# The last three stages of a five-stage tower as one program per engine, with an expert softmax taken by a power on GpSimd

### Which function is being tuned?

```python
def reference(...):
    h = _L0_tok_ref(x, ...)                         # mixture of experts over 1280 inputs
    h = h + _L0_attn_ref(_layernorm(h), ...)        # 16 heads of 32, causal
    h = h + _L0_ffn_ref(_layernorm(h), ...)         # "mem"
    h = h + _L1_attn_ref(_layernorm(h), ...)        # "at1"
    h = h + _L1_ffn_ref(_layernorm(h), ...)         # "ter"
    return h

def _L0_ffn_ref(hidden_states, W_q, keys, down_embed, up_embed, gate_w, up_w, down_w):
    ...                                             # top 8 of 64 x 64 keys for each token: scores, indices
    de = down_embed[indices]
    ue = up_embed[indices]
    ew = jnp.einsum('nh,nkh->nk', x, de)
    ew = jax.nn.silu(ew) * jax.nn.softmax(scores, axis=-1)
    experts_states = jnp.einsum('nk,nkh->nh', ew, ue)
    mlp = jax.nn.silu(x @ gate_w) * (x @ up_w) @ down_w      # 512 -> 2048 -> 512
    return mlp + experts_states

def _L1_attn_ref(X, Wq, Wk, Wv, Wo):                # 16 heads of 64, 8 of keys and values
    ...                                             # projections, rotary embedding of q and k
    att = SOFTCAP * jnp.tanh(q @ k.T * scale / SOFTCAP)
    ...                                             # causal softmax, times v
    return y @ Wo

def _L1_ffn_ref(x, w1, w2, w3):                     # 512 -> 1408 -> 512
    # each weight is first rounded to -1, 0 or 1 (by its mean absolute value)
    hidden = jax.nn.sigmoid(x @ q(w1).T) * (x @ q(w2).T)
    return hidden @ q(w3).T
```

### What was edited?

The three stages become parts whose engine programs run one after the other in a single block, with no barrier between them; all tiles are placed by hand in one map of SBUF, and the 8 PSUM banks are shared. `early` hooks put steps of the next stage among the last units of its forerunner. In the last 9 of the 64 mem units stand at1's norm of four tiles, their turning, and the load and split of its first two weight pieces; its other four pieces follow in new places. In the last 13 of the 70 at1 slots stand ter's norm and turning of block 0 and the rounding of all 11 chunks of W1, while GpSimd rounds W2 from the moment at1's last input projection is done; W3's loads start when at1's last output product is done. ter's later norms on GpSimd all stand behind its 11 chunks of W2. The exponentials of the expert softmax are taken as e to the power of x on GpSimd ahead of each tile's gathers, and their sum by a reduction on VectorE; before, ScalarE took them with Exp and its accumulator.

```diff
...
-    EXP_AT = {3 * i + 3: i for i in range(TILES)}
...
+    def sync(sp, early):
+        for dst, src in ((wq_raw, "w_ret"), (keys[:], "keys"), (steps[:], "steps")):
+            sp.dma_start(dst, a[src]).then_inc(small_in, 16)
+        for n in range(N):
+            if n >= 2:
+                sp.wait_ge(w_ready, n - 1)
+            sp.dma_start(raw[:, n % 2, :], a["w_mlp"][n % UM]).then_inc(raw_loaded[n % 2], 16)
+            early(sp, n)
...
+        for q in range(DUOS):
+            if q % RING == 0:
+                i = q // RING
+                pool.wait_ge(below_ready, i + 1)
+                if i >= 4:
+                    pool.wait_ge(share_step, i - 3)
+                pool.tensor_tensor(expo[:, i % 4, :], base_e[:], below[:, i % 4, :], ALU.pow).then_inc(expo_ready, 1)
+            fetch(q)
...
-                def exponentials(i):
-                    act.wait_ge(below_ready, i + 1)
-                    nc.scalar.activation(expo[:, i % 4, :], below[:, i % 4, :], ACT.Exp,
-                                         accum_out=expo_sum[:, i % 4:i % 4 + 1]).then_inc(expo_ready, 1)
...
+        def shares(i):
+            dve.wait_ge(expo_ready, i + 1)
+            dve.tensor_reduce(expo_sum[:, i % 4:i % 4 + 1], expo[:, i % 4, :], AX.X, ALU.add).then_inc(share_sum, 1)
+            dve.wait_ge(share_sum, 2 * i + 1)
+            dve.reciprocal(expo_sum[:, i % 4:i % 4 + 1], expo_sum[:, i % 4:i % 4 + 1]).then_inc(share_sum, 1)
+            dve.wait_ge(share_sum, 2 * i + 2)
+            if i >= 4:
+                dve.wait_ge(coef_ready, RING * (i - 3))
+            dve.tensor_scalar(share[:, i % 4, :], expo[:, i % 4, :], expo_sum[:, i % 4:i % 4 + 1], None,
+                              ALU.mult).then_inc(share_step, 1)
...
+    turn = [x.rearrange("p (k n) -> p k n", k=DC) for x in bank[0:2]]
+    mm, out_ps, o_ps = bank[2:4], bank[4], bank[7][:, 0:4 * (HD + 1)].rearrange("p (j d) -> p j d", j=4)
...
+    def split_high(act, n):
+        if n < 4:
+            act.wait_ge(raw_loaded[n % 2], 16 * (n // 2 + 1))
+        else:
+            act.wait_ge(landed, 16 * (n - 3))
+        if n == 2:
+            act.wait_ge(mem.unit_used, mem.units)
+        nc.scalar.activation(w[n][:, 0, :], source(n), ACT.Copy).then_inc(w_high, 1)
...
+    def early_sync(sp, n):
+        if n == mem.units - 5:
+            sp.wait_ge(mem.summed, mem.sums)
+            sp.wait_ge(mem.turned, mem.turned_all)
+            for piece in range(2):
+                sp.dma_start(raw[:, piece, :], a["w_at1"][piece]).then_inc(raw_loaded[piece], 16)
+    def early_act(act, n):
+        i = n - (mem.units - 9)
+        if i in (1, 5):
+            split_high(act, i // 5)
+        if 3 <= i < 3 + LEAD:
+            high(act, i - 3)
+    def early_dve(dve, n):
+        i = n - (mem.units - 9)
+        if i == 0:
+            stats(dve, range(0, LEAD))
+        if i in (2, 6):
+            split_low(dve, i // 6)
+        if i == 2:
+            normalise(dve, 0)
+            normalise(dve, 1)
+        if 3 <= i < 3 + LEAD:
+            low(dve, i - 3)
+        if i in (3, 4):
+            normalise(dve, i - 1)
+    def early_pe(pe, n):
+        i = n - (mem.units - 9)
+        if 3 <= i < 3 + LEAD:
+            turn_to(pe, i - 3)
+    def sync(sp):
+        for n in range(2, 4):
+            sp.wait_ge(w_ready, n - 1)
+            sp.dma_start(raw[:, n % 2, :], a["w_at1"][n]).then_inc(raw_loaded[n % 2], 16)
+        sp.wait_ge(mem.hid_ready, mem.units)
+        for dst, src in ((cos, "cos"), (sin, "sin"), (mask, "maskT")):
+            sp.dma_start(dst[:], a[src]).then_inc(small_in, 16)
+        sp.wait_ge(mem.unit_used, mem.units)
+        sp.dma_start(landing[:], a["w_at1"][4]).then_inc(landed, 16)
+        sp.wait_ge(w_ready, 4)
+        for m in range(BLOCKS * FIRST):
+            if m == FIRST:
+                sp.wait_ge(w_ready, 5)
+                sp.dma_start(landing[:], a["w_at1"][5]).then_inc(landed, 16)
+            if m % FIRST < ROPES:
+                d = rope_index(m)
+                sp.wait_ge(in_taken, m + 1)
+                if d >= 2:
+                    sp.wait_ge(rope_ready, d - 1)
+                for r in range(4):
+                    src = slice((r ^ 1) * 32, (r ^ 1) * 32 + 32)
+                    sp.dma_start(swapped[r * 32:r * 32 + 32, d % 2, :], where(m)[src]).then_inc(swap_loaded[d % 2], 16)
+    def gpsimd(pool):
+        pool.wait_ge(mem.queries_ready, 2 * TILES)
+        pool.memset(minus_half[:], -0.5).then_inc(const, 1)
+        pool.wait_ge(mem.summed, mem.sums)
+        pool.memset(v[:, :, :, :, HD:].rearrange("p s t j o -> p (s t) j o"), 1.0).then_inc(const, 1)
...
+        split_high(act, 2)
+        split_high(act, 3)
+        take(0)
+        take(1)
+        take(2)
+        take(3)
+        take(4)
+        take(5)
+        split_high(act, 4)
+        act.wait_ge(const, 2)
+        take(6)
+        take(7)
+        for n in range(N + 6):
+            if n >= 1 and n - 1 < (BLOCKS - 1) * FIRST:
+                take(FIRST + n - 1)
+            if n < N:
+                weights(n)
+            if n == 3:
+                split_high(act, 5)
+            if n == 6:
                 act.wait_ge(w_ready, 6)
...
+            for e in TURN_AT.get(n, ()):
+                high(act, e)
+            early(act, n)
...
+        split_low(dve, 2)
+        split_low(dve, 3)
+        dve.wait_ge(small_in, 48)
+        for m in range(ROPES):
+            rope(m)
+        split_low(dve, 4)
...
+            if n == 3:
+                split_low(dve, 5)
+            early(dve, n)
...
+    turn, x1_ps, x2_ps, out_ps = bank[2:4], bank[5:7], bank[0:2], [bank[4], bank[7]]
...
+    def early_act(act, n):
+        i = n - (att.slots - 13)
+        if 5 <= i < 5 + DC:
+            ln.act_high_chunk(act, 0, i - 5)
+    def early_dve(dve, n):
+        i = n - (att.slots - 13)
+        if i == 0:
+            dve.wait_ge(att.h_added, BT)
+            ln.dve_stats(dve, 0, 0, first=True)
+        if i == 2:
+            ln.dve_normalise(dve, 0, 0)
+        if i == 1 or 3 <= i < FC + 2:
+            round_chunk(dve, W1, 0 if i == 1 else i - 2)
+        if 5 <= i < 5 + DC:
+            ln.dve_low_chunk(dve, 0, i - 5)
+    def early_pe(pe, n):
+        i = n - (att.slots - 13)
+        if i == 5:
+            pe.wait_ge(att.in_taken, att.in_pieces)
+        if 5 <= i < 5 + DC:
+            ln.pe_turn_chunk(pe, 0, i - 5, first=True)
+    def sync(sp):
+        def load(m, f):
+            if f >= RING:
+                sp.wait_ge(w_ready[m], f - RING + 1)
+            sp.dma_start(raw[m][f % RING][:], a["w_ter"][m][:, f * D:(f + 1) * D]).then_inc(raw_loaded[m][f % RING], 16)
+        sp.wait_ge(att.in_done, att.in_pieces)
+        for f in range(FC):
+            load(W1, f)
+            load(W2, f)
+        sp.wait_ge(att.out_done, TILES)
+        for f in range(FC):
+            load(W3, f)
+        for t in range(TILES):
+            sp.wait_ge(h_ready, t + 1)
+            sp.dma_start(out[t], h[:, t, :]).then_inc(stored, 16)
+        sp.wait_ge(stored, TILES * 16)
...
+    def gpsimd(pool):
+        pool.wait_ge(att.in_done, att.in_pieces)
+        ln.pool_start(pool)
+        ln.pool_rstd_block(pool, 0, first=True)
+        for f in range(FC):
+            cols = slice(f * D, (f + 1) * D)
+            src = raw[W2][f % RING][:]
+            pool.wait_ge(raw_loaded[W2][f % RING], 16 * (f // RING + 1))
+            pool.tensor_scalar(w[W2][:, cols], src, bound[:, W2, 0:1], None, ALU.is_gt).then_inc(above_ready[W2], 1)
+            if f:
+                pool.wait_ge(w_ready[W2], f)
+            pool.tensor_scalar(below[:], src, bound[:, W2, 1:2], None, ALU.is_lt).then_inc(below_ready, 1)
+            pool.wait_ge(above_ready[W2], f + 1)
+            pool.wait_ge(below_ready, f + 1)
+            pool.tensor_tensor(w[W2][:, cols], below[:], w[W2][:, cols].bitcast(F32), ALU.subtract).then_inc(w_ready[W2], 1)
+        for b in range(1, NBLK):
+            ln.pool_rstd_block(pool, b)
...
+def last_stages(nc, h, ident, bound, a, out):
...
+    lay(B, mem_w=48 * KB, mem_xT=16 * KB, mem_hidT=8 * KB, mem_wq=4 * KB, mem_xn=32 * KB, mem_found=32 * KB, mem_raw=12 * KB,
+        mem_act_out=4 * KB, mem_hid=2 * KB, mem_query=8 * KB, mem_tile_query=2 * KB, mem_small=0)
+    free = plan["mem_wq"]
+    end = lay(B, w2=16 * KB, w3=16 * KB, w4=16 * KB, w5=16 * KB, at1_oT=8 * KB, w0=16 * KB, w1=16 * KB, at1_raw=16 * KB,
+              at1_xT=16 * KB, at1_xn=4 * KB, at1_qT=16 * KB, at1_late=2 * KB, at1_early=768, at1_kT=8 * KB, at1_v=0)
+    assert plan["w0"] == free and plan["at1_qT"] == plan["mem_raw"] and plan["at1_early"] == plan["mem_query"]
+    plan["at1_w"] = [plan[f"w{n}"] for n in range(6)]
+    COLS, CHUNK = 22 * KB, 2 * KB
+    w0, w2, w4 = plan["w0"], plan["w2"], plan["w4"]
+    left = w0 + COLS
+    plan["ter_w"] = [w0, w2, w4]
+    plan["ter_xn"], plan["ter_below"] = w2 + COLS, w2 + COLS + 8 * KB
```

(256 more changed lines are left out.)

1470 lines of the change are left out of this document (583 added, 887 removed).

### What did one profiled run look like?

The page is one execution under the profiler, slowest core; times in us unless marked ns, Lnnn a source line. Parts: engine busy times, 40 slices in busy tenths (PEclk is TensorE's granted clock), DMA queues, the critical chain, the costliest instruction groups (busy, mean ns, idle before and its releaser), DMA issues. The chain is left out here.

```text
span 2380.1 us, 37458 instructions
## 1 busy us (share of the span) xinstructions
PE 2154.5 (91%) x14662; PEld 1813.7 (76%) x14662; DVE 1465.8 (62%) x3040; ACT 912.5 (38%) x1476; POOL 544.5 (23%) x489
## 2 busy tenths in 40 slices
PE   6999899999959999869989899997699999869998
PEld 4777799999948888648777777786677888647777
DVE  4444666776746766566888888853555555474332
ACT  4322666676624343234444444432322222221221
POOL 0222455455422110012333333300000000072000
PEclk9999899999979999979999999998899999979999
DMA  4110678777743210025656666631311111030000
GB/s 161 45 45 20 244 257 280 265 266 268 249 174 111 65 57 13 2 72 188 248 208 248 223 221 241 226 112 55 95 40 28 32 33 40 19 128 23 19 18 18
DMA packets 81087, 300.76 MB, mean 126 GB/s; under 512 B 14801, under 2 KB 15313, under 8 KB 79633
## 3 DMA queue, kind: packets, MB, share of 16 engines
q0 software_dynamic: 41168, 177.70, 21.5%
q1 hardware_dynamic: 39744, 120.67, 15.2%
HBM read 271.48 MB, written 14.25 MB: 120 GB/s over the span
## 5 line engine op out<-in xcount | busy, mean ns | idle before, releaser
L1620 POOL DMA_INDIRECT mem_found<-in_experts,mem_row x128 | 166.5, 1301 | 342.9 <-DVE h L1827 266.8
L74 PE MATMUL tok_ps<-tok_xT,tok_w 128*128 128x256 f32 (+1 forms) x770 | 240.4, 312 | 1.9 <-DVE tok_xT L653 1.9
L75 PE MATMUL tok_ps<-tok_xT,tok_w 128*128 128x256 f32 (+1 forms) x770 | 235.9, 306 | 0.0
L76 PE MATMUL tok_ps<-tok_xT,tok_w 128*128 128x256 f32 (+1 forms) x770 | 235.9, 306 | 0.0
L74 PE MATMUL mem_gu<-mem_xT,mem_w 128*128 128x512 f32 x512 | 203.1, 397 | 21.3 <-ACT mem_act_out L1681 17.7
L74 PE MATMUL at_mm<-at_xT,at_w 128*128 128x256 f32 x640 | 198.4, 310 | 2.8 <-DVE at_w L2187 1.4
L76 PE MATMUL mem_gu<-mem_xT,mem_w 128*128 128x512 f32 x512 | 199.7, 390 | 0.0
L75 PE MATMUL mem_gu<-mem_xT,mem_w 128*128 128x512 f32 x512 | 199.7, 390 | 0.0
L645 DVE TENSOR_TENSOR tok_w<-tok_landing,tok_w 128x1792 fp32r<-128x1792 f32 x65 | 131.3, 2024 | 100.4 <-ACT tok_w L561 100.4
L75 PE MATMUL at_mm<-at_xT,at_w 128*128 128x256 f32 x640 | 184.0, 288 | 0.0
L76 PE MATMUL at_mm<-at_xT,at_w 128*128 128x256 f32 x640 | 183.9, 287 | 0.0
(11 more groups left out here) (313 smaller groups left out, 5248.3 us busy)
## 6 DMA issues: line engine op xcount, KB each, us to landing
mem_raw<-in_w_mlp SPq DMA_DIRECT2D x64, 768.0 KB, 4.6
tok_x_in<-in_x SPq DMA_DIRECT2D x16, 640.0 KB, 5.7
at_raw<-in_w_at SPq DMA_DIRECT2D x10, 1024.0 KB, 4.9
ysort<-tok_ybuf SPq DMA_DIRECT2D x38, 256.0 KB, 6.2
at_sized<-in_w_ter SPq DMA_DIRECT2D x12, 704.0 KB, 4.1
ter_raw<-in_w_ter SPq DMA_DIRECT2D x33, 256.0 KB, 3.0
at_raw<-at_qT SPq DMA_DIRECT2D x128, 64.0 KB, 2.0
at_raw<-at_kT SPq DMA_DIRECT2D x64, 64.0 KB, 2.0
```

The source lines that it names most:

```text
L74: pe.matmul(out, left[0], right[0], start=start, stop=False)
L75: pe.matmul(out, left[0], right[1], start=False, stop=False)
L76: return pe.matmul(out, left[1], right[0], start=False, stop=stop)
L1620: pool.indirect_dma_start(out=found[:, slot, k, :], out_offset=None, in_=a["experts"][:, :], in_offset=bass.IndirectOffsetOnAxis(ap=row[:, ...
```

### What were the times without the change?

| | |
|---|---|
| time, median of 3 runs | 2379.63 us (2374.53 to 2380.62) |
| profiled execution | 2381.88 us, span 2380.1 us |
| mean granted TensorE clock | 0.961 of full |
| TensorE matmul busy | 2154.5 us (91%) |
| VectorE busy | 1465.8 us (62%) |
| ScalarE busy | 912.5 us (38%) |
| GpSimd busy | 544.5 us (23%) |

### What was expected?

TensorE was taken to bound all three stages, standing idle or slow at the two boundaries and at short waits in mem. Savings of 28 + 25 + 12 = 65 us gave 2315 us, between 2296 and 2334.

### Did it help?

The edit saved 1.7% of the run time.

The changed kernel took 2337.05 us (median of 4 runs, 2333.37 to 2338.70) against 2377.74 us (4 runs, 2374.53 to 2380.62): a ratio of 0.9826, 95% interval 0.9814 to 0.9839. It is faster by about 41 us, where 65 us were forecast, and lies above the forecast's range. The gain is 1.7%, clear of the noise; at a threshold of 2% it counts as "same", an outcome to which the forecast gave 0.02.

A forecast was written before the change was run, and what follows sets the result against it.

The forecast's parts named there:

- 28 us at the boundary from mem to at1: Gap of 56.3 us on TensorE: eight projections (23.5 us), 2 us handover and 3 us turning remain, so 28 us saved.
- 25 us at that from at1 to ter: Gap of 83.4 us on TensorE: 47 us stays, 36 us go; less charges in at1's tail, net 25 us.
- 12 us inside mem: In mem, without Exp the table loads ahead of the gates' Silu go, cutting TensorE's 17.7 us of waits: 12 us saved.
- both mechanisms at the boundaries: At both boundaries norm, turning and weight waits leave the gaps; eight projections (23.5 us) and 47 us of work stay.
- the charge for what was put into mem's tail: At the boundary from mem to at1: 2 us for the handover and 3 us for the turning, now paid in mem.
- The charge for at1's tail: In at1's tail: 3 us for the first turning, 8 us charged for VectorE's 11 W1 roundings ahead of masks and divisions.
- The way to the other side: Slow GpSimd power delays 16 mem tiles 4 us each, at1's heads stop 15 us beyond charge: 2394 us; slower 0.02.

### Why the forecast had the direction right and more than a third of the size wrong

The forecast added three savings: 28 us at the boundary from mem to at1, 25 us at that from at1 to ter, and 12 us inside mem for taking the expert softmax's Exp, and with it the table loads, off ScalarE. By the traces they came out as 23.4 us (from mem's unit 57 to at1's first scores, what was put into mem's tail counted in), 22.0 us (from slot 56 of at1 to ter's first output product) and -2.0 us (mem's first 57 units), 43.4 us in all. The stretches outside them add 5.0 us, so the two profiled executions differ by 48.4 us; the medians moved by 41 us.

**The main cause of the gain** is the end of the two stage boundaries. From mem's last matmul to at1's first scores TensorE needed 56.7 us before and 23.1 us after, with the projections running at a granted clock of 1.00 from the first one; from at1's last matmul to ter's first output products 83.8 us before and 46.7 us after. With the exponential put back on ScalarE and the merged stages kept, the kernel took 0.9804 of the time before, no longer than with the whole change (0.9826), so the softmax's move had no part in the gain. The forecast had both mechanisms at the boundaries: it left 23.5 us for the eight projections and 2 for the handover in the first gap, and 47 us in the second.

**The step that failed most is the 12 us inside mem.** It read TensorE's 17.7 us of waits for ScalarE's Silu, behind 15 table loads of 1.283 us, as time that for the most part goes when the loads go. It did call VectorE nearly full, but took only a little off for that. The loads went, those waits fell to 4.6 us (while TensorE's waits there for VectorE rose from 3.6 to 10.3 us), and 57 units took 523.7 us in place of 521.7. With Exp put back on ScalarE and all else as changed, the waits were 17.6 us again and three units took 27.40 us, against 27.60 without the loads. The waits for the Silu were the place where VectorE's pace came through to TensorE. Read by engine, windows of three units before and of three after show it (columns: window, length, busy time and instructions of PE, weight loads, VectorE, ScalarE and GpSimd, granted clock, DMA share, GB/s):

```profile
1426.23:1453.64 27.41, 25.51 (x113) 20.59 (x113) 24.40 (x62) 11.68 (x21) 10.64 (x8) 1.00 0.68 240
```

```profile
1426.51:1454.11 27.60, 26.08 (x114) 20.41 (x113) 24.56 (x63) 8.82 (x17) 12.32 (x9) 1.00 0.65 238
```

VectorE works 24.40 of 27.41 us. Beside that it waits 0.70 us in each unit for ScalarE's high half of `hidT`, by this row of its waits from 1426.23 to 1508.46 us, nine units; that makes 26.5 us, and the rest are gaps of some hundredths between its dependent small instructions:

```profile
DVE mem_hidT L1849 <- ACT mem_hidT L1687: 6.3, 9, 0.7
```

The Trainium skill, Perfetto Trace Analysis, section Identifying the Most-Contended Engine, says to rank engines by occupancy, but to judge TensorE's headroom by its matrix work against the peak and by its share of weight loads, not by its matmuls' busy time. By the weight loads the trace agrees: in these 27.41 us they fill 20.59 (75%) and VectorE 24.40 (89%), while the matmul column, 25.51 us (93%), makes TensorE look like the full one.

TensorE is still not far behind. Where nothing holds it, a unit takes 8.16 us and the routing products 0.49 us more, so three units need 24.97 us of the 27.41. VectorE's work and its waits together come to more than that, and 2.44 us per three units is the most that relieving VectorE could give.

ScalarE's timeline before shows how VectorE's pace reached TensorE. The second load starts only when VectorE has written the dots; the weight split and then the unit's Silu queue behind it:

```profile
1430.54 0.63 ACT L1687 ACTIVATE mem_hidT<-mem_hid 128x512 fp32r<-128x512 f32 x1 [3.73 <-DVE mem_hid L1847]
1431.19 1.28 ACT L1667 ACT_TABLE_LOAD   x1
1432.49 0.21 ACT L1667 ACTIVATE mem_expo<-mem_below 128x8 f32<-128x8 f32 x1
...
1434.44 1.28 ACT L1675 ACT_TABLE_LOAD   x1 [1.65 <-DVE mem_found L1809]
1435.74 0.20 ACT L1675 ACTIVATE mem_gates<-mem_dots 128x2 f32<-128x2 f32 x1
1435.85 1.47 ACT L1641 ACTIVATE mem_w<-mem_raw 128x1536 fp32r<-128x1536 f32 x1
1437.22 0.57 ACT L1681 ACTIVATE mem_act_out<-mem_gu 128x512 f32<-128x512 f32 x1
```

That made one unit 10.99 us long and the next one 6.93 us, shorter than TensorE's own 8.16 us a unit, because its Silu had only been late and VectorE had gone on. Without the loads the same two are 9.71 and 8.20 us. Late and early cancel; what stays is VectorE's work, and the change added its reduction to it (24.40 to 24.56 us busy, 27.41 to 27.60 us for the three units). When the changed kernel took its dot products over 256 of the 512 elements, which took 2.14 us from VectorE's work in three units, they became 2.14 us shorter (25.46 us) and the kernel took 0.9702 of the time before in place of 0.9826, with no edit to ScalarE or TensorE. That is the shown cause. With the dots halved, putting Exp back did not cost anything either (ratio 0.9695), so I can't name a state of this kernel in which those loads matter.

The Trainium skill, ScalarE: Activation LUTs, section What ACT_TABLE_LOAD costs, gives 1283 ns for a load and about 1380 ns of drain, 2.66 us a switch. The first number is this trace's; of a drain it shows nothing, since the Exp above starts 1.30 us after the start of its load and the load 0.02 us after the end of the ACTIVATE ahead of it; so here the measured 1.28 us stand. Worked out from the page, the 32 loads that went from mem would be an estimate of 85 us on ScalarE; by the trace's 1.283 us they are 41 us, and ScalarE's busy time fell by 46.8 us (912.5 to 865.7). On the kernel's time they were worth nothing.

**The second step that failed** is the charge for what was put into mem's tail: 3 us for the turnings and 2 us for the handover. The handover cost nothing (23.1 us in the gap, where the projections alone were reckoned at 23.5), but mem's last six units took 10.2 us more. The turnings themselves cost about 0.5 us each (from unit 58 to 59 and on to 60 it took 8.64 and 8.65 us, against 8.16). But the first one stands on TensorE's queue one unit too early. VectorE, a unit behind in its own order, first splits mem's weights, then 2.29 us of at1's, and only then writes the norm that TensorE turns. VectorE's timeline of the changed kernel, and the rows of PE's that follow:

```profile
1592.35 1.76 DVE L1754 TENSOR_TENSOR mem_w<-mem_raw,mem_w 128x1536 fp32r<-128x1536 f32 x1 [2.16 <-ACT mem_w L1674]
1594.02 2.29 DVE L2144 TENSOR_TENSOR at_w<-at_raw,at_w 128x2048 fp32r<-128x2048 f32 x1
1596.22 1.00 DVE L2128 TENSOR_SCALAR at_xn<-h,at_moment,at_rstd 128x512 f32<-128x512 f32 x2
```

```profile
1596.82 1.11 PE L2154 MATMUL mem_bank<-ident,at_xn 128*128 128x128 f32 x4 [6.09 <-DVE at_xn L2128]
...
1599.01 0.63 PE L97 MATMUL mem_bank<-mem_xT,mem_w 128*128 128x512 f32 x1
1599.44 0.63 PE L98 MATMUL mem_bank<-mem_xT,mem_w 128*128 128x512 f32 x1
...
1602.59 0.39 PE L97 MATMUL mem_bank<-mem_xT,mem_w 128*128 128x512 f32 x1
1602.82 0.40 PE L98 MATMUL mem_bank<-mem_xT,mem_w 128*128 128x512 f32 x1
```

TensorE stood for 6.09 us, its granted clock was then lower (0.83 in the 20 us around; the next ten matmuls start 0.43 us apart in place of 0.23, and a turning took 1.11 us that takes 0.60 at full clock), and unit 57 to 58 took 16.91 us in place of 8.16. With the turnings and the steps behind them placed one unit later, that unit took 7.61 us and the kernel 0.9782 of the time before in place of 0.9826. In that kernel the stretch from mem's unit 57 to at1's first scores took 81.1 us, against 113.4 before, so without this wait the first boundary gives 32.3 us, more than the 28 forecast.

**The charge for at1's tail** (11 us for turning and VectorE's rounding of W1) was of the right kind and a little small. From the scores of slot 56 to at1's last matmul TensorE needed 38.6 us before (2037.67 to 2076.23) and 53.8 us after (2009.47 to 2063.22). VectorE's work there rose, and TensorE's clock was below full, by these windows, of before and of after (columns as above):

```profile
2038.00:2077.00 39.00, 34.96 (x342) 27.11 (x334) 15.13 (x39) 10.30 (x24) 0.00 (x0) 1.00 0.01 1
```

```profile
2010.00:2063.00 53.00, 40.04 (x349) 31.52 (x345) 41.65 (x76) 13.46 (x29) 43.30 (x29) 0.90 0.36 110
```

TensorE waited for VectorE's softmax division in the middle of it, by this row of PE's waits from 2010 to 2064 us in the changed kernel, against 2.7 us in three waits before:

```profile
PE mem_bank L2398 <- DVE at_raw L2305: 10.0, 4, 3.8
```

That is 15.2 us in place of 11. The gap behind it closed by 37.1 us, where 36 were forecast, and the net saving is 22 us in place of 25. In the traces of the four variants, which leave this part as it is, the same stretch took 53.7 to 57.6 us, so its cost is uncertain by some 4 us. What the W1 roundings alone cost was not tried.

**The way to the other side** was a power on GpSimd so slow that it makes each of the 16 tiles 4 us later, and at1's heads stopped for 15 us more than charged. The power does take 1.67 us for 128x8 elements, but the gathers had room: mem's 57 units took 2.0 us more in all, and three of them 0.19 us more, which VectorE's reduction explains. at1's tail cost 4 us more than charged and not 15.

### What carries over to other kernels?

A wait that ends on engine X is a saving only if X's own order is what paces the loop. Measure the loop's period over as many units as the pattern repeats (here three, 27.41 us), and add up each engine's busy time and its own fixed waits in it: the engine that comes to the period is the one to relieve, down to what the next engine needs (here 24.97 us). Uneven units (10.99, then 6.93) were here a late start followed by an early one, and they cancelled. When a successor's first steps are put among the last units of its forerunner, place the consumer's step a whole unit behind the in-order producer's, counting what the producer has ahead of it: one unit too early cost 8.8 us here.

### What did the runs show of the hardware that I had not expected?

An idle TensorE costs twice. Of the 8.75 us by which one unit grew, 6.09 were waiting and about 2.0 came from the ten matmuls behind it, which started 0.43 us apart in place of 0.23 at the lower granted clock; the rest is the turning itself.

VectorE's 128x512 rounding instruction with two SBUF inputs takes 0.75 us once GpSimd has finished its rounding of W2. In at1's tail, while that goes on, its 11 instances took 1.03 us in the mean, five of them 0.75 us and the longest 1.66 us. The longest three in the trace (1.65 to 1.67 us, at 2028.37, 2062.24 and 2072.06 us) each overlap GpSimd's own instruction with two inputs; that this is the cause is read from the overlap and was not tried. This is the group in the changed kernel from 2012 to 2064 us:

```profile
L2482 DVE SCALAR_TENSOR_TENSOR ter_w<-ter_raw,bound,ter_w 128x512 fp32r<-128x512 f32 x11 | 11.3, 1031 | 0.4
```

Halving a dot's elements (512 to 256) took its VectorE time from 688 to 421 ns only, so about 154 ns of each instruction do not shrink with it (2 times 421 less 688).
